# The last 32 columns of each weight group as the stationary operand

## The diff under test

In each d1 product the last 32 of 512 columns, and in each quarter of d2 the last 32 of 256, become the stationary operand (128 x 32), and the turned rows the moving one, of 4 columns (6 in step 0). That product comes out turned already, in 4 columns of the same PSUM bank. VectorE adds it without a transpose, and transposes 32 columns less. The core of the diff (the wiring of the same additions in step 0 is left out):

```diff
+        BESIDE = 32
+        D1_COLS, D2_COLS = H4 - BESIDE, W4 - BESIDE
...
+        def beside_of(step, i):
+
+            return hid_bank(step, i)[:, D1_COLS:D1_COLS + WITH]
...
+                def add_beside(banked):
+
+                    then(tt(stay[:, KD - 1, :], banked[:, 0:NB], stay[:, KD - 1, :], ALU.add))
...
-                add_turned(1, second, row_bank[:, P:W4])
+                add_turned(1, second, row_bank[:, P:D2_COLS])
+                add_beside(row_bank[:, D2_COLS:W4])
                 dve.wait_ge(used, used_to(step - 1, HALVES - 1))
-                add_turned(0, second, hid_bank(step - 1, 0)[:, 0:P])
+                add_turned(0, second, hid_bank(step - 1, 0)[:, 0:D2_COLS - P])
+                add_beside(hid_bank(step - 1, 0)[:, D2_COLS - P:])
...
+                        if part:
+                            own = beside_of(step, i)[:, 0:NB]
+                            chain.one(tt(hidT[i][:, PER - 1, :], own, hidT[i][:, PER - 1, :], ALU.subtract))
+                        then(tt(hidT[i][:, m, :], turned_rows[:, 0:m.stop - m.start], hidT[i][:, m, :], ALU.subtract))
...
+                moving = min(cols.stop, D2_COLS) - cols.start
                 for n in range(QUARTERS):
-                    last = nc.tensor.matmul(out[32 * n:32 * n + NB, :], hidT[i][:, at, :],
-                                            piece_of(step, h)[:, n * W4 + cols.start:n * W4 + cols.stop], start=start, stop=stop)
+                    part = piece_of(step, h)[:, n * W4 + cols.start:n * W4 + cols.stop]
+                    if cols.stop > D2_COLS:
+                        nc.tensor.matmul(out[32 * n:32 * n + 32, moving:moving + NB], part[:, moving:moving + BESIDE],
+                                         hidT[i][:, at, :], start=start, stop=stop)
+                    last = nc.tensor.matmul(out[32 * n:32 * n + NB, 0:moving], hidT[i][:, at, :], part[:, 0:moving],
+                                            start=start and cols.stop <= D2_COLS, stop=stop, skip_group_check=True)
...
-                            last = nc.tensor.matmul(hid_bank(step, i)[32 * j:32 * j + through, :], tT[:, k, 0:through],
-                                                    piece_of(step, h)[:, j % 2 * H4:(j % 2 + 1) * H4],
-                                                    start=(k == 0), stop=(k == KD - 1))
+                            part = piece_of(step, h)[:, j % 2 * H4:(j % 2 + 1) * H4]
+                            nc.tensor.matmul(beside_of(step, i)[32 * j:32 * j + 32, 0:through], part[:, D1_COLS:H4],
+                                             tT[:, k, 0:through], start=(k == 0), stop=(k == KD - 1))
+                            last = nc.tensor.matmul(hid_bank(step, i)[32 * j:32 * j + through, 0:D1_COLS], tT[:, k, 0:through],
+                                                    part[:, 0:D1_COLS], start=False, stop=(k == KD - 1),
+                                                    skip_group_check=True)
```

More of the change, by code:

```diff
@@ L694, in turn_hid @@
                 dve.wait_ge(used, used_to(step, (i + 1) * PER - 1))
-                then(nc.vector.transpose(hid, hid_bank(step, i)[:, part * W4:(part + 1) * W4]))
-                return slice(part * KD, (part + 1) * KD)
+                cols = W4 if part == 0 else D1_COLS - W4
+                then(nc.vector.transpose(hid[:, 0:cols], hid_bank(step, i)[:, part * W4:part * W4 + cols]))
+                return slice(part * KD, part * KD + cols // 32)
             for i in range(CHUNKS):
@@ L700, in _ @@
                     m = turn_hid(0, i, part)
-                    chain.one(nc.vector.tensor_copy(d1_gamma[i][:, m], hid_blocks[:, :, NB]))
-                    chain.one(tt(d1_beta[i][:, m], hid_blocks[:, :, NB + 1], bias[i][:, m], ALU.add))
-                    ins = tt(hidT[i][:, m, :], turned_rows, beside(bias[i][:, m], NB), ALU.add)
+                    n = m.stop - m.start
+                    if part:
+                        last, own = slice(PER - 1, PER), beside_of(0, i)
+                        chain.one(nc.vector.tensor_copy(d1_gamma[i][:, last], own[:, NB:NB + 1]))
+                        chain.one(tt(d1_beta[i][:, last], own[:, NB + 1:NB + 2], bias[i][:, last], ALU.add))
+                        chain.one(tt(hidT[i][:, PER - 1, :], own[:, 0:NB], bias[i][:, last].broadcast_to([P, NB]), ALU.add))
+                    chain.one(nc.vector.tensor_copy(d1_gamma[i][:, m], hid_blocks[:, 0:n, NB]))
+                    chain.one(tt(d1_beta[i][:, m], hid_blocks[:, 0:n, NB + 1], bias[i][:, m], ALU.add))
+                    ins = tt(hidT[i][:, m, :], turned_rows[:, 0:n], beside(bias[i][:, m], NB), ALU.add)
                     if part:
@@ L711, in add_turned @@
                 def add_turned(block, mine, banked):
-                    then(nc.vector.transpose(hid[:, block * P:(block + 1) * P], banked))
-                    then(tt(stay[:, mine, :], turned_rows[:, block * KD // 2:(block + 1) * KD // 2, :], stay[:, mine, :], ALU.add))
+                    cols, at = banked.shape[1], block * KD // 2
+                    mine = slice(mine.start, mine.start + cols // 32)
+                    then(nc.vector.transpose(hid[:, block * P:block * P + cols], banked))
+                    then(tt(stay[:, mine, :], turned_rows[:, at:at + cols // 32, :], stay[:, mine, :], ALU.add))
+                def add_beside(banked):
+                    then(tt(stay[:, KD - 1, :], banked[:, 0:NB], stay[:, KD - 1, :], ALU.add))
                 def rows_of_block(mine):
@@ L740, in _ @@
                         m = turn_hid(step, i, part)
-                        then(tt(hidT[i][:, m, :], turned_rows, hidT[i][:, m, :], ALU.subtract))
+                        if part:
+                            own = beside_of(step, i)[:, 0:NB]
+                            chain.one(tt(hidT[i][:, PER - 1, :], own, hidT[i][:, PER - 1, :], ALU.subtract))
+                        then(tt(hidT[i][:, m, :], turned_rows[:, 0:m.stop - m.start], hidT[i][:, m, :], ALU.subtract))
                     dve.wait_ge(var_out, deviated)
@@ L999, in _ @@
                     if h == split_from:
-                        d2_product(h, row_bank[:, P:W4], slice(P, W4), False, False).then_inc(used, 1)
+                        d2_product(h, row_bank[:, P:W4], slice(P, W4), False, True).then_inc(used, 1)
                     if step == 0 and h < HALVES - 1:
```

## The computation

```python
thought = x_norm[:, -1, :] @ agg_w + agg_b
for _ in range(4):
    t = layer_norm(thought, pn_gamma, pn_beta)
    t = gelu(t @ d1_w + d1_b)            # d1_w: 1024 x 4096
    thought = thought + (t @ d2_w + d2_b)  # d2_w: 4096 x 1024
broadcast = (thought @ bc_w + bc_b)[:, None, :]
out = x + sigmoid(x @ gate_w + gate_b) * broadcast
```

## The kernel as it stood

| | |
|---|---|
| median of 3 runs | 281.23 us (280.4 to 281.69) |
| profiled execution, its own time | 282.92 us |
| its span (slowest core, core 6) | 280.8 us |
| TensorE matmul busy | 235.3 us, 84% of the span |
| VectorE busy | 70.3 us, 25% |
| chain that ended last | TensorE 61%, DMA 20%, VectorE 13% |
| HBM read | 79.90 MB, 286 GB/s over the span |

### One profiled run, no edit

How to read it: one execution, slowest core, us unless ns; L and a number is a source line. 1 busy time by engine, 2 the same in 40 slices (tenths; PEclk the granted TensorE clock), 3 DMA queues, 4 the chain that set the end, 5 groups by cost and what they waited for, 6 DMA issues and landing times.

```text
span 280.8 us, 5565 instructions; the slowest of 8 cores (276.1 to 280.8 us)
## 1 busy us (share of the span) xinstructions
PE 235.3 (84%) x2486; PEld 124.9 (44%) x2486; DVE 70.3 (25%) x244; ACT 20.1 (7%) x38; POOL 22.1 (8%) x39
## 2 busy tenths in 40 slices
PE   6699848988955839999957766999999999999980
PEld 2699615436423212223302212248834883357840
DVE  3005671023654130200200000332033203320235
ACT  1105030000301000000000000000000000022002
POOL 7000003006000110000000000010001000120000
PEclk9898995989997788999975997999999999888885
DMA  6999999999999999999999996978878878999501
GB/s 193 319 289 351 334 318 351 338 335 338 330 334 320 329 346 320 338 331 345 327 340 310 353 327 215 283 222 242 247 235 270 250 232 254 306 326 330 202 0 75
DMA packets 20518, 80.77 MB, mean 288 GB/s; under 512 B 2680, under 2 KB 2824, under 8 KB 18448
## 3 DMA queue, kind: packets, MB, share of 16 engines
q1 hardware_dynamic: 20204, 80.43, 88.1%
q10 hardware_dynamic: 292, 0.01, 0.1%
HBM read 79.90 MB, written 0.52 MB: 286 GB/s over the span
## 4 chain that ended last, share of the span: by engine, by line
PE 61%; DMA 20%; DVE 13%; issue 2%; ACT 2%; POOL 1%; SPq 1%; DVEq 0%
PE ps L977 21%; PE ps L958 17%; DMA mem<-in_ffn_w_dram 14%; PE ps L857 6%; DMA mem<-in_theta_log_dram 5%; PE ps L939 4%; PE ps L914 3%; PE ps L871 1%; PE ps L880 1%; PE ps L828 1%; DMA mem<-in_x_dram 1%; PE ps L776 1%; PE ps L785 1%; DVE mem L606 1%; POOL mem L405 1%
## 5 line engine op out<-in xcount | busy, mean ns | idle before, releaser
L958 PE MATMUL ps<-mem 128*4 128x256 f32 (+1 forms) x1192 | 69.6, 374 | 11.6 <-DMA mem<-in_ffn_w_dram 11.6
L977 PE MATMUL ps<-mem 128*4 128x512 f32 (+1 forms) x512 | 62.9, 623 | 3.0 <-DVE mem L674 2.4
L958 PEld LDWEIGHTS ps<-mem 128*4 128x4 f32 x1192 | 44.2, 90 | 35.1 <-DMA mem<-in_ffn_w_dram 22.9
L977 PEld LDWEIGHTS ps<-mem 128*4 128x4 f32 (+1 forms) x512 | 18.2, 90 | 39.2 <-issue 37.9
L405 POOL TENSOR_TENSOR mem<-mem 128x4 f32<-128x4 f32 (+1 forms) x9 | 7.3, 813 | 198.3 <-DVE mem L661 151.0
L713 DVE STREAM_TRANSPOSE mem<-ps 128x128 f32<-128x128 f32 x12 | 3.8, 314 | 73.4 <-PE ps L958 73.1
L695 DVE STREAM_TRANSPOSE mem<-ps 128x256 f32<-128x256 f32 x16 | 7.2, 450 | 49.0 <-PE ps L977 48.8
L857 PE MATMUL ps<-mem 128*128 128x512 f32 x32 | 16.6, 683 | 0.8 <-DVE mem L609 0.8
L939 PE MATMUL ps<-mem 128*128 128x512 f32 x32 | 15.9, 618 | 0.0
L809 PE MATMUL ps<-mem 128*128 128x128 f32 x128 | 15.5, 288 | 0.0
L809 PEld LDWEIGHTS ps<-mem 128*128 128x128 f32 x128 | 15.5, 204 | 0.0
(11 more groups left out here) (152 smaller groups left out, 141.7 us busy)
## 6 DMA issues: line engine op xcount, KB each, us to landing
mem<-in_ffn_w_dram SPq DMA_DIRECT2D x103, 512.0 KB, 17.7
mem<-in_WqT_dram SPq DMA_DIRECT2D x4, 1024.0 KB, 16.1
mem<-in_WoT_dram SPq DMA_DIRECT2D x4, 1024.0 KB, 27.8
mem<-in_agg_w_dram SPq DMA_DIRECT2D x4, 1024.0 KB, 21.9
mem<-in_gate_w_dram SPq DMA_DIRECT2D x8, 512.0 KB, 14.0
mem<-in_bc_w_dram SPq DMA_DIRECT2D x8, 512.0 KB, 18.7
mem<-in_WkT_dram SPq DMA_DIRECT2D x1, 1024.0 KB, 8.3
mem<-in_WvT_dram SPq DMA_DIRECT2D x1, 1024.0 KB, 21.6
```

The costliest lines, as they stand in the source:

```text
L958: last = nc.tensor.matmul(out[32 * n:32 * n + NB, :], hidT[i][:, at, :], piece_of(step, h)[:, n * W4 + cols.start:n * W4 + cols.stop], sta ...
L977: last = nc.tensor.matmul(hid_bank(step, i)[32 * j:32 * j + through, :], tT[:, k, 0:through], piece_of(step, h)[:, j % 2 * H4:(j % 2 + 1) ...
```

## On the chip

Slower: a run takes 7.1% more time than it did.

The changed kernel takes 301.42 us (median of 4 runs, 299.6 to 302.32) against 281.46 us: a ratio of 1.0708, 95% interval 1.0643 to 1.0773. It is 20 us slower. Some executions of every kernel are a few per cent longer, with the cores of a die at a lower clock, and are left out here and in what follows.

The account below looks back on a forecast made before the run. The prediction took TensorE to bound steps 1 to 3: 20 ns won on 48 products, about 1 us a step, less 0.2 us for VectorE, net 0.8 us, 2.4 us in all, giving 279.0 us, range 274.5 to 288.0 us.

Parts of the forecast that it names:

- TensorE as busy from end to end in each half of a step: Steps 1 to 3: TensorE bound at clock 1.00, 14.4 us for d1 and 13.97 us for d2, time following moving columns.
- the 2.65 us forecast: Saving per step from removed columns: 0.9 us in d1 and 1.75 us in d2, or 55 ns a product.
- a small product to cost its column group 35 ns: Added beside each of 48 large products per column group: 35 ns, against 55 ns saved, so 20 ns won.
- one load and matmul every 22 ns for 12 us: Rate d2 needs, listed under the strongest way to the other side; bursts had gone at 13 ns.
- a small product of 100 ns and the groups holding each other up: Strongest opposing case: 2.2 us more a step, ending near 288 us; chance of slower by over 0.5%: 0.31.
- 0.2 us a step for VectorE's two more additions: End of a step: two additions of 0.17 us, TensorE's cover a fifth of a microsecond shorter; 0.2 us may come back.
- nothing to change in step 0: Step 0 waits for the loads of the weights, so nothing is to be won there.

## Looking back

### Why the prediction was wrong

**Main cause.** The forecast was 279.0 us, slightly faster; the measured time was 301.4 us. The change adds 384 loads and 384 matmuls to each of four steps, and TensorE's instructions come by DMA in packets of 256, beside the weights that are loaded again in each step. In d2 a load and a matmul now fall due every 26 ns (14.6 us for 560 of each, where no packet is late), so a packet is used up in 3.3 us instead of 5.9, and the next is not there yet. Cutting the d2 products of the old kernel in two, without any small product, brought the same gaps, 128 matmuls apart, and 299.2 us where the old kernel took 285.2. Shrinking the weight loads of steps 1 and 2 in the changed kernel left at most 0.9 us of gaps in the two, and its step 2 took 28.5 us against 28.1 for the old one with equally short loads. More instructions alone bring the gaps, and less traffic beside them takes the gaps away.

**The forecast took TensorE as busy from end to end in each half of a step, so that a half's time goes with its moving columns.** Right in kind as long as no packet is late. With the 32 columns gone and most small products left out, a step took 26.2 us instead of 28.1. Adding what the 8 remaining small products of a group cost gives a saving of 2.4 us, against the 2.65 us forecast.

**It took a small product to cost its column group 35 ns.** Too low. A step with all 48 small products and no lack of instructions took 28.5 us, one with 8 of them 26.2 us: 2.3 us for 40, or 57 ns each. The columns saved 50 (2.4 us over 48), so the exchange is even or slightly worse before any gap. The estimate came from two matmuls of 32 columns that stood alone between large ones and had the same weights; it did not carry over. With this term put right the forecast's own sum would still give about 282 us.

**It put nothing into its sum for the rate of instructions, one load and matmul every 22 ns for 12 us, as a burst had gone at 13 ns each.** This is the step that failed. The burst was of 47 matmuls, less than half a packet, and so said nothing of the rate at which new packets arrive. The forecast saw the dense rate as a risk, but named the wrong mechanism for it, a small product of 100 ns and the groups holding each other up, and priced it at 2.2 us a step. Measured on the slowest core, steps 1 and 2 together grew by 12.6 us. Of these, 7.8 are gaps; some 0.7 is the small products against their columns; 3.0 come from the clock, which was 0.92, 0.98 and 0.91 of full speed in three of the four halves where it had been 1.00 (15.08 x 0.08 + 20.22 x 0.02 + 15.60 x 0.09); about 1 us is left. On the other seven cores the two steps grew by 6.1 to 9.2 us, 3.8 to 6.4 of them gaps.

The clock fell twice on that core in steps 1 and 2:

```profile
188.90:194.00 5.10, 5.10 (x91) 2.30 (x88) 0.00 (x0) 0.00 (x0) 0.00 (x0) 0.81 0.88 263
213.20:216.60 3.40, 3.40 (x50) 1.35 (x42) 0.79 (x4) 0.00 (x0) 0.00 (x0) 0.51 0.17 28
```

The first fall stands in the d1 of step 1, with TensorE busy without a pause since the step began, and the first gap of these steps comes at 201.7 us; so those gaps did not cause it. All eight cores of the changed kernel have it, and in steps 1 and 2 none with light loads or in the old kernel. The second, to the lower level of 1.2 GHz, comes right after the gap of 2.3 us, on this core alone. What brought the first is open.

**It expected 0.2 us a step for VectorE's two more additions.** No run shows a cost: in the changed kernel TensorE waited 0.2 us for VectorE in all of steps 1 to 3.

**It expected nothing to change in step 0.** Nearly so: the slowest core begins step 1 at 178.4 us instead of 176.5.

**Step 3** grew by 5.9 us between the slowest cores, but these ran it at different clocks, the old kernel at 0.87 and 0.81, the new one at 1.00 and 0.92. At a clock of 1.00 the old kernel's step 3 was short, as on its core 0:

```profile
232.70:246.60 13.90, 13.90 (x148) 5.29 (x150) 4.14 (x20) 0.26 (x1) 1.91 (x5) 1.00 0.89 270
246.60:261.20 14.60, 14.58 (x317) 12.64 (x311) 2.80 (x11) 3.57 (x5) 0.85 (x4) 1.00 1.01 335
```

Six of its cores took 28.5 to 29.0 us, and the cores of the changed kernel 38 to 42. So step 3 lost the most, about 10 us, and it has the longest gap of the slowest core, 3.65 us.

The Trainium skill has the shape of this in "Runtime: NRT & Kernel Launch", section "Instruction fetch mechanics": the instruction memory is refilled in blocks of 16 KiB, 256 instructions, by a DMA queue of the sequencer's own. The traces agree, with 31 packets, 0.51 MB, and gaps 128 matmuls apart. The same section of the Trainium skill calls the cost of crossing a block "mostly hidden". In steps 1 and 2 it is so while TensorE needs about 5.9 us for a block; at 2.8 to 3.9 us for a block, a crossing cost up to 2.6 us there on the slowest core and up to 3.65 us in step 3, and the measurement decides. In "DMA: Bandwidth & Descriptors" of the Trainium skill, section "Queues, rings and completion order", each DMA engine takes turns between the queues that have work, packet by packet; the rise of the gaps with the weight traffic fits this, though no run here shows the turns themselves.

### What to carry to other kernels

Count instructions as a resource of their own: divide TensorE's time in the dense stage by its loads and matmuls, and look at how long 256 of them last. Here 3.3 to 3.9 us for 256 brought gaps in every step beside some 200 GB/s of other traffic. With 5.0 us and 260 GB/s seven of eight cores had at most 0.5 us of gaps in two steps, with 5.0 us and 320 GB/s all had 2.0 to 3.5 us in one. The runs don't show a sharp limit. A trade of moving columns for more matmuls has to be judged by that rate over several packets, not by the densest burst in the trace. The quickest test of it is to cut existing matmuls in two and change nothing else.

### What the runs showed of the hardware

- TensorE's instructions arrive in packets of 256 (31 against 19 packets for 3072 more instructions). Between two gaps it ran exactly 128 matmuls, in 2.80 and 3.65 us in the changed kernel and in 3.69 and 3.88 us with the d2 products cut in two.
- Starved of instructions, on the slowest core it stood still for up to 3.65 us at a stretch, with 222 GB/s of other traffic in that half step; with 17 to 19 GB/s, at most 0.9 us of gaps was left in two steps.
- A 128 x 32 load with a matmul of 4 columns, in float32 and twice over, costs its column group 57 ns, about as much as 32 moving columns of a product with 4 stationary ones (50 ns).
